# Where value products, shift rows and small operations stand in a fused cross-attention and expert kernel

## The chip, the cores and the metric

The kernel runs on one core of a Trainium2 chip. The metric is device time of one execution in microseconds; the median of the runs before the change is 220.77 us (three runs, 220.66 to 220.77).

## What is computed

Four batches of 256 tokens with 128 features attend to 512 context rows each (16 heads of 8 features, a mask over the keys, keys and values are the raw context), and a block of nine small gated networks follows, one for every token and eight experts of which two count.

```python
def _L0_xattn_ref(values, key, query, mask, W_out, b_out):
    energy = jnp.einsum('nqhd,nkhd->nhqk', q, k)
    energy = jnp.where(mask == 0, jnp.float32(-1e+20), energy)
    attn = jax.nn.softmax(energy / np.float32(np.sqrt(D)), axis=3)
    out = jnp.einsum('nhqk,nkhd->nqhd', attn, v).reshape(N, Lq, H * D)
    return out @ W_out.T + b_out
...
x = x + _L0_xattn_ref(ctx, ctx, _layernorm(x), mask, W_out, b_out)
x = x + _L0_ffn_ref(_layernorm(x), gate_w, gate_bias, w1, w2, w3, sw1, sw2, sw3)
# ffn: scores = softmax(x @ gate_w.T); top 2 of scores + bias; y = sum of silu(x@w1.T)*(x@w3.T)@w2.T * weight, + shared
```

## The kernel before

**Steps and tiles.** The attention loop has 16 steps: `n = 4 b + g`, batch b, group g of four heads. A step has four key tiles `u` of 128 keys. All engines run the same two loops, each with its own list of work, and meet by semaphores only; each engine's order is written by hand and executed in order.

**Softmax with the maximum ahead.** The row maximum of every query and head must be known before the scores are exponentiated, since the scores are made transposed (keys on partitions). So TensorE first makes plain products of queries and keys (`max_scores`, line 1099, 512 columns, two banks per tile, `c` = 0 and 1), VectorE adds the mask and takes the maximum over the keys (`row_max`, line 813, two instructions per tile), GpSimd splits the maxima into three bfloat16 parts and writes them into rows of the query operand (`shift_parts`, lines 653 to 659), TensorE turns these rows (`misc_op("shift", n)`, line 1052), and ScalarE copies them into the stacked queries (`shift_rows`, line 424). `max_scores` runs LOOK = 7 tiles ahead of the scores. From tile 1 of step 14 there is none left to make. There is one bank for each `c`: a tile's product waits until VectorE has taken the maximum of the tile before (`max_taken`).

**One tile on TensorE.** `scores_free` (wait: exponential of the tile two back; for u = 0 the shift rows), then `max_scores` c = 0, `scores` (line 1136, 256 columns), `max_scores` c = 1, `scores`, `masked` (line 1150, adds the mask by a product with the identity). ScalarE then exponentiates 1024 columns (line 487). Behind the masks come the operations that `misc_ops(n, u, "a")` names, the value products where there are some, and those that `misc_ops(n, u, "b")` names.

**Value products and output.** `values(n - 1, tiles)` (line 1165) multiplies the probabilities of the step before with the values, 16 matmuls for two key tiles; before the change behind u = 0 (tiles 0, 1) and u = 1 (tiles 2, 3). ScalarE copies the result (`pv_copy`, line 431), TensorE turns it (`transpose_out`, line 1174) ahead of u = 3, VectorE divides by the row sum (`normalize`, lines 822 and 826). The first value products of a step wait for the normalization of the step before (`on_ok`), as they share a bank. GpSimd places values of later steps (`place_v`, line 670).

**Small operations.** One bank (MISC) serves them all, and each waits until the one before it has been read (`misc_free`): `turn` (queries of the next batch, line 1044, read by ScalarE), `shift`, `oT` (turns the normalized output, line 1056, read by ScalarE), `wout` (output projection, line 1062, read by VectorE's residual, line 832, followed by statistics), `xT` (turns the normalized rows, line 1066, needs `center` of GpSimd, line 584), `gate` (line 1072, read by VectorE), `cwT`.

**GpSimd's queue** in a step: `shift_parts(n + 1)`, then by group: g = 0 statistics, centering and query parts of the next batch, values; g = 1 the low query parts, then `deviation` and `center` of the batch before, which wait for the statistics behind the residual; g = 2 values, split of keys; g = 3 split of the normalized rows, bias, values; at the end of steps 3, 5, 7, 9, 11, 13 the low half of an expert's weights (`w_low`, line 684). ScalarE makes the high half behind tile 3 of steps 2, 4, ... 12. VectorE converts masks behind tile 0 of steps 1, 3, 7 (line 788) and 2, 6, 10 (line 796), makes statistics behind tile 0 of steps 0, 4, 8, and routes in steps 12 and 14. The expert phase follows step 15.

Of the kernel before, what the change touches and what calls it, by code (L numbers as in the profile page):

```python
# [33 lines left out]
GROUPS = HEADS // GH  # L34
STEPS = B * GROUPS
# [75 lines left out]
def build(nc, x, ctxT, ctx, mask, maskT, wo, bo, gateT, gbias, ffn, cst, idb, outT, comb):  # L111
    with ExitStack() as st:
# [147 lines left out]
        def misc_ops(n, u, place):  # L260
            b, g = divmod(n, GROUPS)
            at = (g, u, place)
            ops = []
            if (u, place) == (1 if n else 2, "b") and n + 1 < STEPS:
                ops.append(("shift", n + 1))
            if b + 1 < B:
                ops += {(1, 3, "b"): [("turn", 2 * b + 2)], (3, 3, "a"): [("turn", 2 * b + 3)]}.get(at, [])
            if b:
                ops += {(1, 0, "a"): [("oT", b - 1)], (1, 1, "a"): [("wout", b - 1)], (2, 0, "b"): [("xT", b - 1)],
                        (2, 3, "a"): [("gate", b - 1)]}.get(at, [])  # L270
            if (n, u, place) == CWT0:
                ops.append(("cwT", 0))
            return ops
# [3 lines left out]
        CWT0 = (GROUPS * 3 + 3, 0, "b")  # L277
        MASKS_AT = [(1, 0), (3, 0), (7, 0)]
        TURNED_AT = [(2, 0), (6, 0), (10, 0)]
        VALUES_AT = {0: (0, 1), 1: (2, 3)}  # L280
        TURN_AT = 3
        HIGH_AT = [(2, 3), (4, 3), (6, 3), (8, 3), (10, 3), (12, 3)]
        LOW_AT = [3, 5, 7, 9, 11, 13]
        misc_all = [("turn", 0), ("turn", 1), ("shift", 0)]
# [108 lines left out]
        def _(act):  # L393
# [87 lines left out]
            for n in range(STEPS):  # L481
                for u in range(KT):
                    act.wait_ge(scored, KT * n + u + 1)
                    if n >= 2 and u == 0:
                        act.wait_ge(pv_ok, n - 1)
                    bank = 2 * (u % 2)
                    nc.scalar.activation(prob[n % 2][:, u].rearrange("p j q -> p (j q)"),  # L487
                                         ps[:, bank:bank + 2, :].rearrange("p a q -> p (a q)"),
                                         ACT.Exp, scale=SCALE).then_inc(exp_ok, 1)
                    for op in misc_ops(n, u, "a"):  # L490
                        misc_use(*op)
                    if u == max(VALUES_AT) and n:
                        pv_copy(n - 1)
                    for op in misc_ops(n, u, "b"):
                        misc_use(*op)
                    if (n, u) == ROUTE0:
                        route_exp(0)
                    if (n, u) in HIGH_AT:
                        w_high(HIGH_AT.index((n, u)))
# [62 lines left out]
        def _(pool):  # L562
# [98 lines left out]
            def place_v(n):  # L661

                b, g = divmod(n, GROUPS)
                if n >= GROUPS:
                    pool.wait_ge(pv_ok, n - GROUPS + 1)
                if n == GROUPS:
                    pool.wait_ge(v_in, 16)
                src = vN[:, KT * b:KT * b + KT, :].rearrange("p k (r c d) -> p k c r d", c=CG, d=DH)
                for c in range(CG):
                    G.tensor_copy(v_st[:, g, :, 2 * c:2 * c + 2, 0:DH], src[:, :, c, 2 * g:2 * g + 2, :]  # L670
                                  ).then_inc(v_placed, 1)
# [25 lines left out]
            for n in range(STEPS):  # L697
                b, g = divmod(n, GROUPS)
                if n + 1 < STEPS:
                    shift_parts(n + 1)  # L700
                if g == 0:
                    if b + 1 < B:
                        if b == 0:
                            pool.wait_ge(x_in, 16)
                        deviation(0, b + 1)
                        center(0, b + 1)
                        q_high(b + 1)
                    if n == 0:
                        for k in range(1, GROUPS):
                            place_v(k)  # L710
                    elif n + GROUPS - 1 < STEPS:
                        place_v(n + GROUPS - 1)
                if g == 1:
                    if b + 1 < B:
                        q_low(b + 1)
                    if b:
                        deviation(1, b - 1)
                        center(1, b - 1)
                    else:
                        G.memset(k_st[2][:].bitcast(U32), MINUS_ONES).then_inc(k_preset[2], 1)  # L720
                if g == 2:
                    for k in (n + 2, n + 3):
                        if k < STEPS:
                            place_v(k)
                    if 1 < b + 2 < B:
                        split_k(b + 2)
                if g == 3:
                    if b:
                        split_x(b - 1)
                    else:  # L730
                        G.memset(k_st[3][:].bitcast(U32), MINUS_ONES).then_inc(k_preset[3], 1)
                    add_bias(b)
                    if n + GROUPS - 1 < STEPS:
                        place_v(n + GROUPS - 1)
                for e, at in enumerate(LOW_AT):
                    if at == n:
                        w_low(e)
# [19 lines left out]
        def _(dve):  # L757
# [59 lines left out]
            def normalize(n):  # L817

                b, g = divmod(n, GROUPS)
                dve.wait_ge(pvt_ok, n + 1)  # L820
                o = ps[:, PVB, SQ:2 * SQ].rearrange("p (t j d) -> p t j d", t=QT, j=GH)
                V.reciprocal(rsum[:], o[:, :, :, SUM_ROW]).then_inc(rsum_ok, 1)
                dve.wait_ge(rsum_ok, n + 1)
                if g == 0 and b:
                    dve.wait_ge(misc_written, misc_at["oT", b - 1] + 1)
                V.tensor_tensor(o_nat[:, :, GH * g:GH * (g + 1), :], o[:, :, :, 0:DH],
                                rsum[:].unsqueeze(3).broadcast_to([P, QT, GH, DH]), ALU.mult).then_inc(on_ok, 1)
# [96 lines left out]
            for n in range(STEPS):  # L924
                b, g = divmod(n, GROUPS)
                for u in range(KT):
                    if KT * n + u + LOOK < TILES:
                        row_max(*divmod(KT * n + u + LOOK, KT))
                    if u == TURN_AT and n:
                        normalize(n - 1)  # L930
                    for op in misc_ops(n, u, "a"):
                        misc_use(*op)
                    for op in misc_ops(n, u, "b"):
                        misc_use(*op)
                    if (n, u) in TURNED_AT:
                        masks_turned(TURNED_AT.index((n, u)) + 1)
                    if (n, u) in MASKS_AT:
                        masks(MASKS_AT.index((n, u)) + 1)
                    if (g, u) == (0, 0) and b + 1 < B:
                        stats(0, b + 1)  # L940
                    if (n, u) == ROUTE0:
                        route_scores(0)
                    if (n, u) == RANKS0[0]:
                        route_bias(0)
                    if (n, u) == RANKS0[1]:
                        route_ranks()
                    if (n, u) == RANKS0[2]:
                        route_weights(0)
# [68 lines left out]
        def _(pe):  # L1017
# [214 lines left out]
            for n in range(STEPS):  # L1232
                for u in range(KT):
                    if (n, u) == (STEPS - 1, 0):
                        pe.wait_ge(max_taken, QT * GH * STEPS)
                        h1(0)
                    if u == TURN_AT and n:
                        transpose_out(n - 1)
                    scores_free(n, u)
                    if (n, u) == (0, 0):  # L1240
                        for c in range(CG):
                            scores(n, u, c)
                        masked(n, u)
                    if n == 0:
                        fill(3)
                    for c in range(CG):
                        if KT * n + u + LOOK < TILES:
                            max_scores(*divmod(KT * n + u + LOOK, KT), [c])
                        if (n, u) != (0, 0):
                            scores(n, u, 1 - c)  # L1250
                    if (n, u) != (0, 0):
                        masked(n, u)
                    for op in misc_ops(n, u, "a"):
                        misc_op(*op)
                    if u in VALUES_AT and n:
                        values(n - 1, VALUES_AT[u])
                    for op in misc_ops(n, u, "b"):
                        misc_op(*op)

# [101 lines left out]
```

## Time and profile before

| | us |
|---|---|
| median of three runs | 220.77 |
| the profiled execution | 220.63 |
| its span, first to last instruction | 218.8 |
| TensorE busy | 200.9 |
| VectorE busy | 167.1 |
| ScalarE busy | 144.9 |
| GpSimd busy | 130.6 |

The span is what the trace shows; 1.8 us of the execution lie around it. The attention loop reaches to about 131 us, the expert phase fills the rest. Times of instructions are from the start of the span. A busy TensorE is not TensorE at its peak, since ends of matmuls are modelled. The granted TensorE clock is 1.000 of full speed over the span.

### The profile page before, as it was taken

What the parts mean: (1) busy time and instruction counts of PE and PEld (TensorE: products, weight loads), DVE (VectorE), ACT (ScalarE), POOL (GpSimd) and SP (SyncE); (2) the same over time, 40 slices, a digit from 0 to 9 for tenths busy, and PEclk for the clock granted to TensorE, in tenths of its full rate; (3) what the DMA queues carried; (4) which work ended last, traced back from release to release, by engine and by line L of the source; (5) the groups of instructions that cost most, each with busy time, mean ns of one, the idle gap of its engine ahead of it and who ended that gap; (6) DMA issues with size and microseconds to landing.
All of it is one profiled execution on the core that took longest, in us unless ns stands there. A gap on an engine that the chain in (4) does not pass through costs nothing.

```text
span 218.8 us, 5605 instructions
## 1 busy us (share of the span) xinstructions
PE 200.9 (92%) x2166; PEld 125.7 (57%) x2166; DVE 167.1 (76%) x420; ACT 144.9 (66%) x181; POOL 130.6 (60%) x219
## 2 busy tenths in 40 slices
PE   1799899999999999999999999999599999999993
PEld 1464445454555545555444546786378788888871
DVE  4999988998789887987889601799975865775673
ACT  4672679888787887787977778475364456465441
POOL 6067996788897787918218500695529557657600
PEclk9999999999999999999999999999999999999999
DMA  6745992744026320030000015020042305120003
GB/s 180 233 102 106 290 344 82 188 103 147 3 70 213 86 72 3 11 112 6 3 0 3 3 18 191 21 89 0 0 148 74 137 10 168 48 82 17 0 0 96
DMA packets 14858, 18.91 MB, mean 86 GB/s; under 512 B 1456, under 2 KB 9456, under 8 KB 14832
## 3 DMA queue, kind: packets, MB, share of 16 engines
q1 hardware_dynamic: 14224, 18.17, 27.9%
q10 hardware_dynamic: 608, 0.39, 0.7%
q8 instruction: 17, 0.28, 0.6%
q14 instruction: 9, 0.07, 0.1%
HBM read 14.59 MB, written 0.56 MB: 69 GB/s over the span
## 4 chain that ended last, share of the span: by engine, by line
PE 63%; DVE 24%; DMA 4%; issue 3%; POOL 2%; ACT 2%; DVEq 0%
PE ps L1180 23%; PE ps L1165 15%; DVE junk L813 13%; PE ps L1099 8%; PE ps L1150 4%; PE ps L1136 4%; PE ps L1052 2%; PE ps L1044 2%; DMA vN<-in_ctx 2%; DVE g_p L966 2%; DVE prob L961 2%; POOL prob L746 2%; DMA prob<-comb_dram 1%; PE ps L1062 1%; DVE k_st L966 1%
## 5 line engine op out<-in xcount | busy, mean ns | idle before, releaser
L813 DVE CUSTOM_DVE_ANT_0 junk<-ps,mask_b 128x512 bf16<-128x512 f32 x128 | 82.5, 688 | 12.2 <-PE ps L1099 11.9
L487 ACT ACTIVATE prob<-ps 128x1024 f32<-128x1024 f32 x64 | 65.5, 1026 | 21.8 <-PE ps L1150 21.6
L746 POOL TENSOR_TENSOR prob<-prob 128x512 f32<-128x512 f32 x32 | 43.6, 1382 | 39.3 <-ACT prob L505 32.7
L1099 PE MATMUL ps<-k_st,q_st 51*64 51x512 bf16 x256 | 42.9, 391 | 5.5 <-DVE rmax L813 0.8
L1180 PE MATMUL ps<-xn_p,w_p 128*128 128x512 f32 x168 | 42.8, 398 | 0.2 <-DVE g_p L966 0.2
L1136 PE MATMUL ps<-q_st,k_st 51*64 51x256 bf16 x512 | 41.9, 278 | 0.0
L1180 PEld LDWEIGHTS ps<-xn_p,w_p 128*128 128x128 f32 x168 | 30.9, 188 | 7.5 <-DVE g_p L966 0.6
L1165 PE MATMUL ps<-prob,v_st 128*32 128x256 f32 x512 | 34.1, 385 | 0.2 <-ACT prob L487 0.2
L505 ACT ACTIVATE prob<-ps 128x1024 f32<-128x1024 f32 x17 | 17.5, 1028 | 17.4 <-PE ps L1180 15.5
L1099 PEld LDWEIGHTS ps<-k_st,q_st 51*64 51x64 bf16 x256 | 13.8, 104 | 25.7 <-issue 12.4
L1150 PE MATMUL ps<-mask_t,identb 64*64 64x512 bf16 x128 | 24.7, 377 | 0.0
L1150 PE MATMUL ps<-mask_s,identb 64*64 64x512 bf16 x128 | 24.7, 378 | 0.0
L1165 PEld LDWEIGHTS ps<-prob,v_st 128*32 128x32 f32 x512 | 13.5, 109 | 14.6 <-ACT prob L487 5.9
L653 POOL CAST q_wide<-rmax 128x8 bf16<-128x8 f32 x16 | 6.1, 380 | 20.4 <-DVE rmax L813 20.4
L1136 PEld LDWEIGHTS ps<-q_st,k_st 51*64 51x64 bf16 x512 | 16.3, 105 | 1.7 <-issue 1.3
L961 DVE TENSOR_TENSOR ps<-prob,ps 128x1024 f32<-128x1024 f32 x11 | 13.5, 1227 | 3.3 <-POOL prob L746 2.7
L1205 PE MATMUL ps<-identb 128*128 128x256 bf16 x48 | 8.7, 320 | 4.7 <-DMA identb<-in_idb 4.7
L1150 PEld LDWEIGHTS ps<-mask_s,identb 64*64 64x64 bf16 x128 | 12.6, 106 | 0.0
L1180 PE MATMUL ps<-g_p,w_p 128*128 128x512 f32 x42 | 11.0, 398 | 1.7 <-DVE g_p L966 1.7
L1150 PEld LDWEIGHTS ps<-mask_t,identb 64*64 64x64 bf16 x128 | 12.4, 106 | 0.0
L1180 PE MATMUL ps<-xn_p,k_st 128*128 128x512 f32 x48 | 12.3, 398 | 0.0
L966 DVE TENSOR_TENSOR g_p<-ps,g_p 128x1024 fp32r<-128x1024 f32 x6 | 7.3, 1224 | 6.1 <-ACT g_p L512 6.1
(129 smaller groups left out, 335.8 us busy)
## 6 DMA issues: line engine op xcount, KB each, us to landing
prob<-comb_dram SPq DMA_DIRECT2D x16, 256.0 KB, 3.3
w_raw<-in_ffn SPq DMA_DIRECT2D x9, 384.0 KB, 3.4
k_st<-k_part SPq DMA_DIRECT2D x36, 64.0 KB
mask_i<-in_mask SPq DMA_DIRECT2D x4, 512.0 KB, 5.6
mask_ti<-in_maskT SPq DMA_DIRECT2D x4, 512.0 KB, 5.6
mask_s<-mask_t SPq DMA_DIRECT2D x8, 128.0 KB, 3.1
vN<-in_ctx SPq DMA_DIRECT2D x1, 768.0 KB, 8.6
kT<-in_ctxT SPq DMA_DIRECT2D x1, 512.0 KB, 8.8
```

The source lines that it names most:

```text
L487: nc.scalar.activation(prob[n % 2][:, u].rearrange("p j q -> p (j q)"), ps[:, bank:bank + 2, :].rearrange("p a q -> p (a q)"), ACT.Exp, sc ...
L505: nc.scalar.activation(sil[v % 2], ps[:, H1(v):H1(v) + MT, :].rearrange("p m t -> p (m t)"), ACT.Silu).then_inc(sil_ok, 1)
L746: G.tensor_tensor(own, own, cb[k % 3], ALU.mult).then_inc(scaled_ok, 1)
L813: V.tensor_tensor_reduce(out=junk[:, c, :], in0=ps[:, max_bank(n, w, c), :], in1=mask_b[:, QT * b + t, :], scale=1.0, scalar=LOWEST, op0=A ...
L961: V.tensor_tensor(product(v), sil[v % 2], ps[:, bank:bank + MT, :].rearrange("p m t -> p (m t)"), ALU.mult).then_inc(gat_ok, 1)
L966: V.tensor_tensor(g_p[v % 2][1].rearrange("p m t -> p (m t)"), product(v), g_p[v % 2][0].bitcast(F32).rearrange("p m t -> p (m t)"), ALU.s ...
L1099: ins = T.matmul(ps[half:half + RG, max_bank(n, w, c), :], rows(q_st, b, c)[:, 2 * g + i, P * t + half:P * t + half + RG], rows(k_st, b, c ...
L1136: T.matmul(ps[half:half + RG, 2 * (u % 2) + c, SQ * i:SQ * (i + 1)], rows(k_st, b, c)[:, 2 * g + i, P * u + half:P * u + half + RG], rows( ...
L1150: ins = T.matmul(ps[half:half + RG, 2 * (u % 2) + c, :].rearrange("p (i q) -> p i q", i=2), identb[RG * c:RG * (c + 1), 0, RG * c:RG * (c ...
L1165: ins = T.matmul(ps[32 * j:32 * j + 32, PVB, 0:SQ], v_st[:, n % GROUPS, u, j, :], prob[n % 2][:, u, j, :], start=(u == 0), stop=(u == KT - 1),
L1180: ins = T.matmul(ps[:, bank, :], lhs[a], rhs[b], start=start and k == 0, stop=stop and k == 2, skip_group_check=True)
L1205: T.matmul(ps[:, PVB, 0:2 * P], identb[:, 0, :], identb[:].rearrange("p a b -> p (a b)"), start=True, stop=True)
```

## The change

Only the order on the engines changes; no instruction is added or removed. Value products go behind u = 1 and u = 3 (in the last step u = 1 and u = 2). The shift rows go behind u = 2, ahead of anything else there. The output transposes and the normalization go behind u = 0 of the next step, for step n - 2; the last step also takes n - 1 at u = 3. `oT` moves from tile 0 to behind the value products of tile 1, `wout` from tile 1 to tile 3, `xT` from tile 0 to behind the value products of tile 1. GpSimd places the values of step n + 2 in each step n from 2 to 13, at the end of its list but ahead of `w_low`.

```diff
-            if (u, place) == (1 if n else 2, "b") and n + 1 < STEPS:
+            if (u, place) == (2, "a") and n + 1 < STEPS:
                 ops.append(("shift", n + 1))
...
-                ops += {(1, 0, "a"): [("oT", b - 1)], (1, 1, "a"): [("wout", b - 1)], (2, 0, "b"): [("xT", b - 1)],
+                ops += {(1, 1, "b"): [("oT", b - 1)], (1, 3, "a"): [("wout", b - 1)], (2, 1, "b"): [("xT", b - 1)],
                         (2, 3, "a"): [("gate", b - 1)]}.get(at, [])
...
-        VALUES_AT = {0: (0, 1), 1: (2, 3)}
-        TURN_AT = 3
+        def values_at(n):
+            return {1: (0, 1), 3 if n < STEPS - 1 else 2: (2, 3)}
+        def turned_at(n, u):
+            return [k for k, at in ((n - 2, 0), (n - 1, 3 if n == STEPS - 1 else None)) if u == at and k >= 0]
@@ ScalarE @@
-                    if u == max(VALUES_AT) and n:
+                    if u == max(values_at(n)) and n:
                         pv_copy(n - 1)
@@ GpSimd @@
-                    elif n + GROUPS - 1 < STEPS:
-                        place_v(n + GROUPS - 1)
...
-                    for k in (n + 2, n + 3):
-                        if k < STEPS:
-                            place_v(k)
...
-                    if n + GROUPS - 1 < STEPS:
-                        place_v(n + GROUPS - 1)
+                if 2 <= n < STEPS - 2:
+                    place_v(n + 2)
@@ VectorE @@
-                    if u == TURN_AT and n:
-                        normalize(n - 1)
+                    for k in turned_at(n, u):
+                        normalize(k)
@@ TensorE @@
-                    if u == TURN_AT and n:
-                        transpose_out(n - 1)
                     scores_free(n, u)
...
-                    if u in VALUES_AT and n:
-                        values(n - 1, VALUES_AT[u])
+                    for k in turned_at(n, u):
+                        transpose_out(k)
+                    if u in values_at(n) and n:
+                        values(n - 1, values_at(n)[u])
```

## Rows read from the trace of the kernel before

**Rows 1.** The page: busy time (share of the span) of each engine.
```profile
PE 200.9 (92%) x2166; PEld 125.7 (57%) x2166; DVE 167.1 (76%) x420; ACT 144.9 (66%) x181; POOL 130.6 (60%) x219
```
**Rows 2.** Waits, 27 to 119 us: total us, times, longest.
```profile
PEld ps L1099 <- DVE rmax L813: 6.8, 18, 0.4
```
**Rows 3.** Timeline, TensorE, step 6: start us, duration us, engine, line, operation.
```profile
64.12 1.07 PE L1165 MATMUL ps<-prob,v_st 128*32 128x256 f32 x16
65.12 0.40 PE L1052 MATMUL ps<-identb,q_wide 128*128 128x128 bf16 x4
65.45 0.40 PE L1099 MATMUL ps<-k_st,q_st 51*64 51x512 bf16 x2
...
66.22 0.44 PE L1174 MATMUL ps<-cs,pv_sb 128*128 128x128 f32 x2
66.74 0.40 PE L1099 MATMUL ps<-k_st,q_st 51*64 51x512 bf16 x2
...
67.26 0.40 PE L1099 MATMUL ps<-k_st,q_st 51*64 51x512 bf16 x2
...
67.82 0.61 PE L1072 MATMUL ps<-gate_sb,xn 128*128 128x8 f32 x4
68.36 0.40 PE L1099 MATMUL ps<-k_st,q_st 51*64 51x512 bf16 x2
```
**Rows 4.** Timeline, VectorE, steps 5 and 6: row maxima, the first pair around a normalization.
```profile
60.62 0.69 DVE L813 CUSTOM_DVE_ANT_0 junk<-ps,mask_b 128x512 bf16<-128x512 f32 x1
...
61.64 0.69 DVE L813 CUSTOM_DVE_ANT_0 junk<-ps,mask_b 128x512 bf16<-128x512 f32 x1
...
65.89 0.69 DVE L813 CUSTOM_DVE_ANT_0 junk<-ps,mask_b 128x512 bf16<-128x512 f32 x1 [0.66 <-PE ps L1099]
...
66.51 0.69 DVE L813 CUSTOM_DVE_ANT_0 junk<-ps,mask_b 128x512 bf16<-128x512 f32 x1
```
**Rows 5.** Chain of waits, step 5: start us, length us, what.
```profile
54.22 0.37 PE ps L1056 x2
...
56.37 0.64 PE ps L1062 x4
...
60.71 0.55 PE ps L1044 x8
```
**Rows 6.** Timeline, VectorE and GpSimd: mask conversions, and the first shift part twice.
```profile
34.86 0.62 POOL L653 CAST q_wide<-rmax 128x8 bf16<-128x8 f32 x1 [1.35 <-DVE rmax L813]
...
70.09 0.69 DVE L788 TENSOR_SCALAR mask_b<-mask_i 128x1024 bf16<-128x1024 int32 x1
...
105.55 0.22 POOL L653 CAST q_wide<-rmax 128x8 bf16<-128x8 f32 x1 [1.72 <-DVE rmax L813]
```
**Rows 7.** Timeline, ScalarE, step 6: shift copy, exponential, next instruction.
```profile
65.56 0.59 ACT L424 COPY q_st<-ps 128x512 bf16<-128x512 bf16 x1
...
67.95 1.02 ACT L487 ACTIVATE prob<-ps 128x1024 f32<-128x1024 f32 x1 [0.58 <-PE ps L1150]
68.87 0.82 ACT L460 CAST w_p<-w_raw 128x768 fp32r<-128x768 f32 x1
```
**Rows 8.** Timeline: residual on VectorE and last shift part on GpSimd, steps 5/6 and 13/14.
```profile
57.31 0.42 DVE L832 TENSOR_TENSOR xs<-ps,xs 128x256 f32<-128x256 f32 x1
...
64.50 0.23 POOL L659 TENSOR_TENSOR q_wide<-s_rest,q_wide 128x8 bf16<-128x8 f32 x1
...
114.42 0.42 DVE L832 TENSOR_TENSOR xs<-ps,xs 128x256 f32<-128x256 f32 x1
...
121.06 0.28 POOL L659 TENSOR_TENSOR q_wide<-s_rest,q_wide 128x8 bf16<-128x8 f32 x1
```
**Rows 9.** Timeline, TensorE: value products of steps 14 and 15, then the last ones.
```profile
119.05 1.07 PE L1165 MATMUL ps<-prob,v_st 128*32 128x256 f32 x16
...
126.42 1.07 PE L1165 MATMUL ps<-prob,v_st 128*32 128x256 f32 x16
...
130.98 1.93 PE L1165 MATMUL ps<-prob,v_st 128*32 128x256 f32 x32 [0.20 <-ACT prob L487]
```

## The prediction

> **What bounds the kernel now.** I read the page first, then the chain of waits, then the timeline of one step of the attention loop. TensorE is busy for 92% of the span [rows 1], so the kernel looks full. But matmul ends are modelled, and the share hides short waits: between 27 and 119 us the waits view has TensorE's weight loads of the row-maximum products (line 1099) held 18 times by VectorE's row maxima [rows 2], and the timeline shows where. The reader should follow step 6 [rows 3, 4]. Its scores need row maxima that are made seven tiles ahead; each tile makes two products of 512 columns into one bank each, and VectorE must have read a bank before the next tile may write it.
>
> Four distances come out of those rows. T is the start of a tile's first row-maximum product, C the start of the second, E the end of the tile's masks, where the next kind of work starts.
> - Unheld tile: 65.45 to 66.22, E = T + 0.77 (I use 0.78).
> - Value products of two key tiles: 64.12 to 65.12, 1.00. Shift transposes 65.12 to 65.45, 0.33.
> - VectorE starts the first maximum at 65.89, T + 0.44, the second 0.62 later.
> - TensorE gets the banks back 0.85 after the start of the first maximum (65.89 to 66.74) and 0.75 after that of the second (66.51 to 67.26). The held tile ends 0.56 after C (67.26 to 67.82).
> So a tile without value products and its successor last 0.44 + 0.62 + 0.75 + 0.56 = 2.37 up to the second's masks (65.45 to 67.82 in the rows), whatever stands between them if that is under 0.5 us: VectorE sets the end, and TensorE does 1.56 of tile work in it. The output transposes (0.37, the form and size of L1056 in [rows 5]) are already hidden there.
>
> **Part 1: even spacing.** Before, tiles 0 and 1 carry value products (heavy), 2 and 3 don't (light). Step before = 2 x 1.78 + 0.33 + 2.37 = 6.26, plus any small operation behind tile 3. If one stands there (turn 0.55 [rows 5], gate 67.82 to 68.36 [rows 3]), the next tile's banks are free by then. If none does, tile 0 is held once more: second maximum of tile 3 starts at 2.35, C = 3.10, masks end 3.66 instead of 2.37 + 0.78 = 3.15, 0.51 lost: 6.77.
> After, the order is light, heavy, light, heavy: two pairs of 2.37 + 1.00 = 3.37, so 6.74. Shift and output transposes are hidden, one in each pair. But all other small operations now stand next to value products, where VectorE has long finished: they are added in full. Against before that is +0.48 (6.74 - 6.26) in the 8 steps of 1 to 13 that had an operation in the cover of tile 3 (1, 3, 5, 6, 7, 9, 10, 11) and -0.03 in the 5 others: 3.84 - 0.15 = 3.7. Step 1 inherits a head start of VectorE from step 0, two light tiles: -0.3. Sum +3.4.
>
> **Part 2: VectorE's other work moves into a light tile's shadow.** The normalization now comes behind tile 0's maxima (1.02 from maximum to maximum instead of 0.61, [rows 4]); the next maximum starts at T + 2.08, its banks are free 1.4 later, at 3.45, while TensorE is back at 3.37 and needs the second one at 3.62: nothing lost. The mask conversions and input statistics also stand behind tile 0, once beside two heavy tiles. A conversion takes 0.69 [rows 6]; like the maxima, 0.69 long and 0.61 to 0.62 from start to start [rows 4], it holds the next by some 0.60. Then tile 2's second product waits until 1.06 + 1.02 + 0.60 + 0.62 + 0.75 = 4.05 instead of 3.62; tile 3 recovers most, since its own hold is measured from tile 2: worked through, 0.15 is left in steps 3 and 7, 0.24 in step 2, 0.2 in steps 4 and 8 (statistics), 0.1 in step 12. Sum +1.0. What shares VectorE with GpSimd here is visible: GpSimd's cast at 34.86 takes 0.62 beside a mask conversion, 0.22 at 105.55 without one [rows 6].
>
> By the Trainium skill (SBUF — State Buffer, "SBUF: two separate sides") the two engines lock a shared port pair for a whole instruction, and the loser waits. The rows agree. By that rule a conversion that now meets a GpSimd instruction would wait for its rest, as long as the small GpSimd instructions of 0.22 or a part of the longer ones; over six steps that would be 1 to 3 us, an estimate from the 0.22 and 0.62 of these rows, where the sum above has 1.0.
>
> **Part 3: shift rows behind tile 2 instead of tile 1.** ScalarE copies them behind tile 2's exponential: exp starts 0.13 after E (67.82 to 67.95), the next instruction 0.92 later, and the shift copy takes 0.59 [rows 7]. With 0.15 for the semaphore (an estimate from the rows: 0.13 from the masks' end to the exponential, 0.15 more than a maximum's 0.69 until its bank is written again) the shared bank is free at E2 + 1.79. TensorE finishes tile 3's masks at E2 + 1.59 and three moved operations (projection, gate, turn) stand exactly there, ahead of the value products: they wait. In steps 5, 9, 11, 13 that is 0.2; in 3 and 7, where tile 2 ends late (part 2) and tile 3 has caught up, 0.5. Sum +1.7. Before, the copy had a whole light pair.
>
> **Part 4: the GpSimd queue.** The projection moves from tile 1 to tile 3. Behind it hang residual and statistics (VectorE), then in GpSimd's queue: deviation, centering, values of a later step, the low half of an expert weight, and only then the shift parts of the step after next. Before, residual start to the last shift part's start is 57.31 to 64.50, with its own 0.23 it ends at 64.73: 7.42; in step 13, 114.42 to 121.34, 6.92 [rows 8]. The shift transposes ran at 65.12, 0.4 after it. In step 5 after (T = 0): E1 = 2.37, value products 3.37, output transpose oT 3.74, E2 4.52, shift 4.85, C3 5.55, E3 6.11, projection 6.30 to 6.94 (0.64, [rows 5]), residual at 7.02, value products to 7.94, turn to 8.49. Shift parts come at 7.02 + 7.42 + 0.37 for the values of step 7, which now stand in this queue: 14.8, or 14.4 without the slow cast that met a mask conversion. In step 6 that is 5.9 to 6.3 behind its start, but TensorE is at the shift at about 5.0 (T2 = 3.95 with the turned masks, E2 = 5.03). So the shift starts at 6.0, its copy is out 1.2 later, gate, value products: 8.8, against 6.74 + 0.91 of small operations. +1.15 each in steps 6 and 10, sum +2.3.
>
> Step 14 has no row maxima behind tile 0 and nothing that gives the wait back. Before, from 119.05 to 126.42 [rows 9] TensorE is never held. After: tile 0's transposes end 1.15, tile 1 1.72, value products wait for the normalization until 2.28 and end 3.28, transposes of the normalized rows 3.65, tile 2 4.22, then the shift parts: 7.02 + 6.92 + 0.37 - 7.94 = 6.4, start 6.5. Tile 3 7.40, gate waits for the copy until 7.7, 8.24, value products 9.24, the first expert product of 1.5, tile 0 of step 15 at 11.37. Less 0.78: 10.6 against 7.37, +3.2.
>
> **Part 5: the last step.** Value products behind tiles 1 and 2, then transposes and normalization of step 14 stand directly ahead of the last value products, which wait for it; before they lay one tile earlier. 5.4 from tile 0's masks to the last value products against 130.98 - 126.42 = 4.56 [rows 9]: +0.9. The expert phase hangs on it entirely and moves as one piece.
>
> **Sum.** 3.4 + 1.0 + 1.7 + 2.3 + 3.2 + 0.9 = +12.5. The profiled execution took 220.63 (span 218.8, 1.8 around it); 233.1 after. It lies 0.14 below the median 220.77, so against the median 233.3. Value placements of GpSimd (0.4 each, same number, spread over steps) cost nothing except where counted: no reader is near. SyncE's queue only sees a weight load some 2 us later in steps 6 and 10, with a step or more in hand.
>
> **Unknown costs.** Whether a hold of exactly 2.37 returns behind each heavy tile: the rows before show it once per step, 13 times; taken as is. The output transposes now wait for ScalarE's copy of the bank: value products end, copy 0.13 + 0.37 later, needed at 0.78; below nothing isn't possible, above at most 0.3 (a delayed weight conversion of 0.8 lies behind it, not ahead); taken 0. The GpSimd chain may be shorter, by the slow cast (0.5) and by the wait for maxima that ended late before; or longer by port conflicts.
>
> **Rivals.**
> - Forecast, all parts: 233.3, chance 0.70.
> - The chain of part 4 isn't late (centering or the weight half run earlier than I put them): part 4 falls to the copy waits, 2.3 to 0.5 and 3.2 to 0.5: 228.8. For it: GpSimd has idle time and only 0.2 to 0.5 of the chain is certain to be serial with the maxima. Against: both ends of the 7.4 us are in the rows, twice. 0.14.
> - More waits than counted: transposes held by ScalarE's copy and conversions held by GpSimd, 0.3 to 0.4 in each of 13 steps: 233.3 + 4.5 = 237.8. 0.09.
> - Other side: even spacing does what it looks like. Place: the second row-maximum product behind each light tile. If a bank came back within 0.35 instead of 0.75, a light tile with its 0.33 or 0.37 would cover it, and all of today's holds go: 8 steps x 0.44 + 5 x 0.95 = 8.3, so 212.5, or about 217 with part 4. It decides at a return of 0.35 behind the start of the second maximum, which runs 0.62 alone; only if the pair were shifted by a lead that VectorE keeps could that be. 0.05.
> - The change has no effect (order not as written): 220.8; the order is by hand on each engine. 0.02.
>
> **How the numbers follow.** The likeliest case gives 233.3. The low end takes in most of the second case and the smaller bounds, 227; the high end half of the third, 237. About 0.2% (0.4 us) is what a measurement here can tell from no change. Faster 0.05, same 0.02, slower 0.93.
>
> **What would show it.** Step length from value product to value product 6.7 without small operations; row-maximum products held twice per step, in tiles 1 and 3, at T + 0.85 and 0.75 behind the maxima; the operation ahead of the second value products waiting for ScalarE's shift copy; in steps 6, 10 and 14 the shift transposes waiting for GpSimd line 659, by 1, 1 and over 2 us; ScalarE and VectorE idle more. Wrong would be: tile 1 or 3 not held, shift parts there before tile 2's masks end, or an expert phase of another length than before.

## The result and the profile after

The changed kernel takes 237.5 us (median of four runs, 236.66 to 240.64) against 220.77 before, ratio 1.0744, interval 1.0718 to 1.0769. The forecast was 233.3, range 227 to 237: the direction was right, and the time is 0.5 us above the range. The ratio leaves out the longest run, 240.64 us at a mean granted clock of 0.954 (the others: 236.66 to 237.72 us at 0.971 to 0.977); it is the profiled one, with a span of 238.8, so its stretches of low clock are longer than theirs.

The page after, busy times and the two lines of the slices that matter (40 slices of 6 us):

```profile
PE 213.1 (89%) x2166; PEld 130.1 (54%) x2166; DVE 168.8 (71%) x420; ACT 145.0 (61%) x181; POOL 130.6 (55%) x219
...
PE   2899899999979999979999589899969999999993
PEclk9999999999985999977999958999999999999998
```

GpSimd and ScalarE do what they did in [rows 1], VectorE 1.7 us more, but TensorE is busy for 12.2 us more with the same 2166 matmuls. That can't be waiting. The clock line says what it is: three dips, which the kernel before doesn't have (1.000 over its whole span). The windows view of the first dip, in step 6 (columns: busy us and instructions of TensorE, its loads, VectorE, ScalarE, GpSimd, then granted clock, DMA share, GB/s):

```profile
66.00:68.00 2.00, 1.83 (x30) 0.70 (x22) 1.82 (x7) 1.15 (x3) 2.00 (x4) 1.00 0.00 0
68.00:69.40 1.40, 0.01 (x1) 0.04 (x2) 0.64 (x4) 0.91 (x1) 1.17 (x6) 1.00 0.18 31
69.40:70.00 0.60, 0.60 (x14) 0.50 (x18) 0.00 (x0) 0.19 (x1) 0.52 (x2) 1.00 0.94 195
70.00:71.00 1.00, 1.00 (x17) 0.39 (x7) 0.85 (x3) 0.44 (x2) 1.00 (x1) 0.52 0.91 334
71.00:73.00 2.00, 2.00 (x16) 1.37 (x20) 0.64 (x3) 0.98 (x1) 1.86 (x4) 0.50 0.83 212
...
75.00:77.00 2.00, 2.00 (x22) 1.00 (x18) 1.81 (x8) 1.02 (x1) 1.09 (x3) 0.53 0.57 166
77.00:78.00 1.00, 1.00 (x20) 0.42 (x16) 1.00 (x3) 0.84 (x1) 0.89 (x3) 1.00 0.46 132
```

TensorE did nothing for 1.4 us and worked on for 0.6 us at the full clock; then it was granted half, the 1.2 GHz level, for some 7 us in which it was busy all the time. The Trainium skill (TensorE: Matmul & The Clock Gate, "Part 1: The HAM clock gate") says that the throttled state is the default and activity releases it. The trace fits that: the full clock came back only behind those 7 us of work. So a stop can cost more than its own length, and here it does.

The timeline of TensorE over the same place, answering to [rows 3]:

```profile
66.88 0.40 PE L1101 MATMUL ps<-k_st,q_st 51*64 51x512 bf16 x2
...
69.39 0.38 PE L1054 MATMUL ps<-identb,q_wide 128*128 128x128 bf16 x4 [1.56 <-POOL q_wide L666]
...
71.80 1.94 PE L1167 MATMUL ps<-prob,v_st 128*32 128x256 f32 x16
73.67 0.63 PE L1101 MATMUL ps<-k_st,q_st 51*64 51x512 bf16 x2
```

The shift transposes wait 1.56 us for GpSimd's last shift part, and the value products behind them take 1.94 instead of the 1.07 of [rows 3]. What kept GpSimd is in the chain of waits, answering to [rows 8]:

```profile
60.95 0.73 PE ps L1064 x4
...
61.70 0.44 DVE xs L834
...
63.34 0.72 POOL rstd L581
...
64.16 1.92 POOL xhat L591 x2
66.07 0.35 POOL v_st L677 x2
66.43 1.77 POOL w_p L691
...
69.02 0.24 POOL q_wide L666
69.26 0.14 issue
69.39 0.38 PE ps L1054 x4
```

Projection, residual, centering, values of a later step, weight half, shift parts: the queue of Part 4, link by link. The table gives steps, from a step's first value products to the next step's (before: those of tile 0; even spacing: those of tile 1); "terms" adds up the forecast's terms for the step. Columns e1 to e5 are the experiments below:

| step | before | terms | after | e1_fill | e2_wlow | e4_old_spacing | e5_shift2 |
|---|---|---|---|---|---|---|---|
| 1 | 6.81 | 7.29 | 7.30 | 7.30 | 7.30 | 6.56 | 6.56 |
| 2 | 6.77 | 6.98 | 6.86 | 6.86 | 6.86 | 6.48 | 6.48 |
| 3 | 6.81 | 7.94 | 7.80 | 7.80 | 7.80 | 6.56 | 6.56 |
| 4 | 7.13 | 6.94 | 6.91 | 6.91 | 6.91 | 6.48 | 6.84 |
| 5 | 7.45 | 8.49 | 8.38 | 8.38 | 8.38 | 8.33 | 7.20 |
| 6 | 7.17 | 8.8 | 11.52 | 8.84 | 7.86 | 10.34 | 6.92 |
| 11 | 6.81 | 7.49 | 7.38 | 7.38 | 7.37 | 8.81 | 6.56 |
| 12 | 7.14 | 6.84 | 6.74 | 6.74 | 6.75 | 6.48 | 6.84 |
| 14 | 7.37 | 10.6 | 13.62 | 10.73 | 10.60 | 13.82 | 7.77 |

In e4_old_spacing the stretch of low clock behind step 10 reaches into step 11, hence its 8.81.

### The profile page after: what moved, and what is told of

It reads as the page before. It is cut to its first block, busy times and chain, and to the rows that moved or that the text cites. A ratio compares the mean times of both kernels' runs of the same rounds, so it can differ in the third digit from the quotient of the medians.

```text
span 238.8 us, 5605 instructions
## 1 busy us (share of the span) xinstructions
PE 213.1 (89%) x2166; PEld 130.1 (54%) x2166; DVE 168.8 (71%) x420; ACT 145.0 (61%) x181; POOL 130.6 (55%) x219
## 4 chain that ended last, share of the span: by engine, by line
PE 53%; DVE 26%; POOL 9%; issue 4%; DMA 4%; ACT 2%; POOLq 0%; DVEq 0%
PE ps L1182 22%; DVE junk L815 12%; PE ps L1167 10%; PE ps L1101 7%; PE ps L1152 3%; PE ps L1138 3%; POOL xhat L591 2%; DMA vN<-in_ctx 2%; DVE g_p L968 2%; DVE prob L963 1%; POOL w_p L691 1%; POOL prob L748 1%; DMA prob<-comb_dram 1%; PE ps L1046 1%; PE ps L1054 1%
## 5 line engine op out<-in xcount | busy, mean ns | idle before, releaser
L1101 PE MATMUL ps<-k_st,q_st 51*64 51x512 bf16 x256 | 46.9, 411 | 6.0 <-DVE rmax L815 1.3
L1138 PE MATMUL ps<-q_st,k_st 51*64 51x256 bf16 x512 | 46.3, 292 | 0.0
L1182 PE MATMUL ps<-xn_p,w_p 128*128 128x512 f32 x168 | 44.1, 407 | 0.4 <-DVE g_p L968 0.4
L1167 PE MATMUL ps<-prob,v_st 128*32 128x256 f32 x512 | 36.6, 408 | 1.2 <-DVE o_nat L828 1.2
L1152 PE MATMUL ps<-mask_s,identb 64*64 64x512 bf16 x128 | 26.3, 401 | 0.0
L1152 PE MATMUL ps<-mask_t,identb 64*64 64x512 bf16 x128 | 26.2, 401 | 0.0
L660 POOL CAST q_wide<-rmax 128x8 bf16<-128x8 f32 x16 | 4.1, 259 | 28.9 <-DVE rmax L815 28.9
L1152 PEld LDWEIGHTS ps<-mask_t,identb 64*64 64x64 bf16 x128 | 13.4, 112 | 0.1
L431 ACT COPY q_st<-ps 128x512 bf16<-128x512 bf16 x16 | 9.3, 581 | 6.2 <-PE ps L1054 6.2
L824 DVE RECIPROCAL rsum<-ps 128x8 f32<-128x8 f32 x16 | 3.3, 204 | 12.8 <-PE ps L1176 12.8
```

The costliest lines, as they stand in the source:

```text
L431: nc.scalar.copy(q_st[b][:, 2 * g:2 * g + 2, :].rearrange("p r q -> p (r q)"), ps[:, MISC, 0:SQ].bitcast(BF16)).then_inc(shift_ok, 1)
L1101: ins = T.matmul(ps[half:half + RG, max_bank(n, w, c), :], rows(q_st, b, c)[:, 2 * g + i, P * t + half:P * t + half + RG], rows(k_st, b, c ...
L1138: T.matmul(ps[half:half + RG, 2 * (u % 2) + c, SQ * i:SQ * (i + 1)], rows(k_st, b, c)[:, 2 * g + i, P * u + half:P * u + half + RG], rows( ...
L1152: ins = T.matmul(ps[half:half + RG, 2 * (u % 2) + c, :].rearrange("p (i q) -> p i q", i=2), identb[RG * c:RG * (c + 1), 0, RG * c:RG * (c ...
L1167: ins = T.matmul(ps[32 * j:32 * j + 32, PVB, 0:SQ], v_st[:, n % GROUPS, u, j, :], prob[n % 2][:, u, j, :], start=(u == 0), stop=(u == KT - 1),
L1182: ins = T.matmul(ps[:, bank, :], lhs[a], rhs[b], start=start and k == 0, stop=stop and k == 2, skip_group_check=True)
```

## The experiments

Two theories on why the time is above the forecast. A: the waits are as forecast, and the clock that falls behind three of them is the rest. B: the waits themselves are longer or more than forecast, and the clock is a companion.

**e1_fill.** Matmuls nobody reads, where TensorE would stop:

```diff
                 if what == "shift":
+                    for _ in range({7: 12, 11: 12, 15: 24}.get(i, 0)):
+                        T.matmul(out[:, 0:2 * P], identb[:, 0, :], identb[:].rearrange("p a b -> p (a b)"),
+                                 start=True, stop=True)
                     pe.wait_ge(sp_ok, i + 1)
```

> The changed kernel with 12, 12 and 24 matmuls of 256 columns put ahead of the wait for the shift parts of steps 7, 11 and 15, into the small-operation bank, which the shift transposes overwrite; nothing is left out. Theory A (the late shift parts stop TensorE in steps 6, 10 and 14, and the clock that falls to half behind each stop costs the rest): the shift transposes start at the same places as in the changed kernel, the granted clock stays near 1.00, and the time falls by the cost of the clock alone, about 5 us, to about 232. Theory B (the low clock goes along with the waits and costs nothing of its own, TensorE would have waited for others anyway): within 1 us of 237.3. Theory C (extra matmuls only add work): 1 to 3 us slower.

Measured 233.15 us, ratio 1.0558 (1.0522 to 1.0594). Timeline of TensorE and windows of the same stretch (columns as above):

```profile
67.77 1.48 PE L1050 MATMUL ps<-identb 128*128 128x256 bf16 x12
69.32 0.40 PE L1057 MATMUL ps<-identb,q_wide 128*128 128x128 bf16 x4
```
```profile
67.00:69.30 2.30, 2.25 (x28) 1.36 (x24) 1.46 (x6) 1.38 (x2) 2.08 (x6) 1.00 0.01 5
69.30:71.00 1.70, 1.68 (x28) 1.24 (x29) 0.90 (x3) 1.04 (x2) 1.62 (x2) 1.00 0.86 286
```

The shift transposes start where they did (69.32 against 69.39), the clock stays at 1.00, and the three steps fall from 11.52, 11.52 and 13.62 to 8.84, 8.83 and 10.73. 48 extra matmuls make the kernel faster by 1.0744 - 1.0558, 4.1 us, where about 5 were expected. A holds and B falls. At nearly full clock (0.985 to 0.997 in its four runs) the kernel is 12.1 us above the kernel before on that chip (233.15 - 221.04); the forecast had 12.5.

**e2_wlow.** The low weight half behind the next shift parts:

```diff
                     shift_parts(n + 1)
+                for e, at in enumerate(LOW_AT):
+                    if at == n - 1:
+                        w_low(e)
...
-                for e, at in enumerate(LOW_AT):
-                    if at == n:
-                        w_low(e)
```

> The changed kernel with the low half of an expert weight moved on GpSimd behind the next step's shift parts. Theory A (the weight half is the link that makes the shift parts late): they come 1.8 us earlier; in steps 6 and 10 TensorE hardly waits (1.55 us less stop), in step 14 about 1.2 us are left of 3; the clock stays near 1.00; time about 228. Rival (the stops come from ScalarE's copy or the small-operation bank, not from GpSimd's queue): less than 2 us gained, about 236.

Measured 229.77, ratio 1.0402 (1.0370 to 1.0434). Step 6 is 7.86, 3.7 us under the changed kernel, 1.0 of it from the wait and 2.7 from the clock. Theory A was 1.8 us too low. The weight half is the link that tips steps 6 and 10. In step 14 a stop of 1.17 us remains, behind which the profile shows half the clock:

```profile
130.00:132.00 2.00, 1.89 (x28) 1.14 (x24) 0.17 (x1) 1.49 (x2) 1.92 (x3) 0.82 0.00 0
132.00:134.00 2.00, 2.00 (x11) 1.05 (x4) 0.00 (x0) 0.37 (x1) 0.89 (x2) 0.50 0.00 0
```

**e8_wlow_fill.** e2_wlow and 16 such matmuls ahead of that last wait (`{15: 16}`).

> The kernel of e2_wlow with 16 matmuls of 256 columns ahead of the wait for the last shift parts, in step 14; nothing is left out. Theory A (the 1.5 us stop left there puts the clock to half for about 4 us, which costs 2 us): granted clock 1.00, 227.9. Rival (that stretch is bound by something other than TensorE's clock): 229.8.

Measured 230.39, ratio 1.0431 (1.0402 to 1.0460), which can't be told from e2_wlow's. In the profile step 14 went from 10.60 to 9.56 with the clock at 1.00 there. But the fill, 16 matmuls in 1.76 us (129.20 to 130.96), was longer than the stop of 1.17 us that it covered, and in this profile the clock was low from about 11 to 14.5 us, in the start-up, where e2_wlow's was not; the first step begins 1 us later for it. Where the stop is small, filling it is a draw. Two of e2_wlow's four runs had 1.000 over the span without any fill.

**e3_wout_late.** The kernel before with one operation moved:

```diff
-{(1, 0, "a"): [("oT", b - 1)], (1, 1, "a"): [("wout", b - 1)], ...
+{(1, 0, "a"): [("oT", b - 1)], (1, 3, "a"): [("wout", b - 1)], ...
```

> The kernel before with the output projection alone moved from tile 1 to tile 3 of steps 5, 9 and 13. Theory A (moving the projection is what makes GpSimd's chain late, whatever the spacing of the value products): centering late by about 1.3 us and shift parts by another 1.2 in steps 6 and 10, about 3 in step 14, with the clock at half behind some of them: 229 to 235. Rival (the even spacing of the value products is the main cost): within 2 us of 220.8.

Measured 233.5, ratio 1.0573 (1.0513 to 1.0632). The move of the projection alone costs three quarters of what the whole change costs. Chain of waits in steps 5 and 6:

```profile
60.99 0.42 DVE xs L832
...
63.45 1.92 POOL xhat L584 x2
65.37 0.14 issue
65.51 0.41 PE ps L1066 x2
...
66.69 1.67 PE ps L1165 x16
```

Here TensorE already stops at the turn of the normalized rows, which needs the centering; steps 5, 6 and 14 take 8.24, 10.24 and 13.31 instead of 7.45, 7.17 and 7.37, while steps 1 to 4 are unchanged.

**e4_old_spacing.** The changed kernel with value products, output transposes and normalization where they were (`values_at` gives `{0: (0, 1), 1: (2, 3)}`, `turned_at` gives n - 1 at u = 3).

> The changed kernel with value products, output transposes and normalization back where the kernel before has them, all else as changed. Theory A (spacing costs 3.4 + 1.0 us at full clock, the GpSimd chain stays late by 2 to 2.4 us in steps 6 and 10): 232 to 236. Rival (spacing is the main cost, 10 us or more): 222 to 227.

Measured 234.33, in Theory A's range; the runs go from 229.28 at a mean clock of 0.984 to 234.79 at 0.954. The steps are sharper: only the spacing differs between this column and "after", and in steps 1 to 4, where nothing is late, the even spacing costs 0.74, 0.38, 1.24 and 0.43 us. Step 3 has all three of the forecast's parts, step 2 no small operation. The column holds something the forecast didn't say: steps 1 to 4 are shorter than before, 6.56 and 6.48 against 6.81 and 6.77. Moving the shift rows is good by itself.

**e5_shift2.** So that alone, on the kernel before:

```diff
-            if (u, place) == (1 if n else 2, "b") and n + 1 < STEPS:
+            if (u, place) == (2, "a") and n + 1 < STEPS:
```

> The kernel before with the shift rows alone moved, from behind tile 1 to behind tile 2. Theory A (the pair of tiles without value products hides 0.33 us more, as the steps of e4_old_spacing show with 6.48 and 6.56 us against 6.77 and 6.81): 13 steps x 0.25 to 0.33 us less, 216.8 to 217.7. Rival (ScalarE's later copy holds the gate and turn operations behind tile 3 and the next step's scores, as Part 3 of the prediction says, and takes it back): 220 to 221.

Measured 217.97, ratio 0.9872 (0.9854 to 0.9891), 1.3% faster than the kernel before and just above Theory A's 217.7. Timeline of TensorE, step 6, against [rows 3]:

```profile
63.90 0.40 PE L1099 MATMUL ps<-k_st,q_st 51*64 51x512 bf16 x2
...
64.68 0.40 PE L1052 MATMUL ps<-identb,q_wide 128*128 128x128 bf16 x4
64.91 0.39 PE L1174 MATMUL ps<-cs,pv_sb 128*128 128x128 f32 x2
65.23 0.40 PE L1099 MATMUL ps<-k_st,q_st 51*64 51x512 bf16 x2
65.71 0.40 PE L1099 MATMUL ps<-k_st,q_st 51*64 51x512 bf16 x2
...
66.35 0.61 PE L1072 MATMUL ps<-gate_sb,xn 128*128 128x8 f32 x4
```

Shift and output transposes both fit into the pair of tiles that VectorE sets: 63.90 to 66.35 is 2.45 with both, against 2.37 with one. The 0.08 more is most likely the gate's wait for ScalarE's copy. Step 14, without row maxima, hides nothing and pays the copy: 7.77 against 7.37.

This kernel's profile also has a stretch of low clock, in the expert phase, behind a wait that every version has there. Timeline and window of e5_shift2, then those of the kernel before:

```profile
151.70 2.67 PE L1180 MATMUL ps<-g_p,w_p 128*128 128x512 f32 x6 [1.81 <-DVE g_p L966]
152.00:155.00 3.00, 2.95 (x8) 1.85 (x7) 2.93 (x4) 0.17 (x1) 2.21 (x2) 0.51 0.00 0
```
```profile
154.63 1.67 PE L1180 MATMUL ps<-g_p,w_p 128*128 128x512 f32 x6 [1.67 <-DVE g_p L966]
154.60:157.00 2.40, 1.67 (x6) 1.05 (x6) 2.33 (x3) 0.00 (x0) 2.40 (x2) 1.00 0.00 0
```

After nearly the same stop the clock fell in one profile and stayed in the other.

**e9_best.** e5_shift2 with step 14's shift rows left behind tile 1:

```diff
+            if (u, place) == ((1, "b") if n == STEPS - 2 else (2, "a")) and n + 1 < STEPS:
```

> The kernel of e5_shift2 with the shift rows of step 14 left behind tile 1, where no row maxima follow and nothing is hidden. Theory A (in step 14 the gate operation waits for ScalarE's shift copy, 7.77 us from step 14 to 15 against 7.37 before): 7.37 again, 0.4 us less than e5_shift2, 217.5. Rival (the 0.4 us come from elsewhere in the step): 217.9, step unchanged.

Measured 217.68, ratio 0.9855 (0.9839 to 0.9872); step 14 is 7.37 again. Three microseconds faster than before, with one condition changed. Against e5_shift2 the intervals overlap; the step says it, the time doesn't.

**e7_shift1.** The opposite on the changed side: e2_wlow with the shift rows back behind tile 1.

> The kernel of e2_wlow with the shift rows back behind tile 1. Theory A (moving them hid 0.33 us per step and cost 0.2 to 0.4 us of waiting for ScalarE's copy where an operation stands ahead of the value products of tile 3): steps 2, 4, 8 and 12 longer by 0.33, steps 3 and 7 unchanged, steps 6 and 10 longer by about 0.9 since the shift parts are wanted earlier: 233 to 234. Rival (the waits for the copy cost more than was hidden): 228 or less.

Measured 243.83, ratio 1.1031 (1.1002 to 1.1061): the right sign, but 10 us more than theory A. Steps 2, 3 and 12 are 7.23, 7.78 and 7.07, within 0.1 of it; steps 4 and 8 rise by 0.17 and 0.16, half of what it says. Step 5 is 9.41 instead of 8.38, and steps 9 and 13 rise by the same 1.0:

```profile
59.21 0.38 PE L1054 MATMUL ps<-identb,q_wide 128*128 128x128 bf16 x4
60.27 0.44 PE L1058 MATMUL ps<-cs,o_nat 128*128 128x128 f32 x2 [0.68 <-ACT q_st L431]
```

Two small operations now stand directly behind each other in the one bank: the second waits until ScalarE has copied the first. The same happens to the turn of the normalized rows in steps 6 and 10, which then also carries the late shift parts (9.83 each instead of 7.86). Steps 1 to 13 together are 8.7 us longer than e2_wlow's, at a granted clock of 1.00, so most of what Theory A lacked is waits. Step 14 adds 4.1 (14.70 against 10.60): its shift transposes wait longer, and behind them the clock was half for 10 us, against 3.4 in e2_wlow's profile. Timeline of TensorE there:

```profile
138.10 0.38 PE L1054 MATMUL ps<-identb,q_wide 128*128 128x128 bf16 x4 [2.10 <-POOL q_wide L666]
139.16 0.69 PE L1068 MATMUL ps<-cs,xhat 128*128 128x128 f32 x2 [0.68 <-ACT q_st L431]
```

The table of orders has to be read for neighbours in a bank, not only for cover.

**e6_masks1.** e2_wlow with the six mask conversions behind tile 1 (`MASKS_AT`, `TURNED_AT` with 1 for 0).

> The kernel of e2_wlow with the six mask conversions of VectorE behind tile 1 (which has value products in this order) instead of tile 0. Theory A (a conversion behind tile 0 delays the next tile's maxima and so TensorE): steps 3 and 7 fall from 7.80 to 7.38 us, step 2 from 6.86 to 6.74, steps 6 and 10 from 7.86 to about 7.65; 1.3 us less than e2_wlow, 228.4. Rival (conversions are covered by the value products either way): 229.8, steps unchanged.

Measured 231.24, ratio 1.0426 (1.0370 to 1.0483), where Theory A had 228.4; the interval overlaps e2_wlow's, so the time alone decides nothing. Step 7 fell to 7.41 from 7.80 as forecast, step 6 to 7.73 from 7.86, but steps 1 and 3 rose, from 7.30 to 7.56 and from 7.80 to 8.57. Timeline in step 3, GpSimd, VectorE, TensorE:

```profile
43.10 1.80 POOL L736 MEMSET k_st<- 128x2048 uint32 x1
43.52 1.92 DVE L790 TENSOR_SCALAR mask_b<-mask_i 128x1024 bf16<-128x1024 int32 x1
...
46.20 0.40 PE L1101 MATMUL ps<-k_st,q_st 51*64 51x512 bf16 x2 [1.39 <-DVE rmax L815]
```

The conversion takes 1.92 instead of 0.69 [rows 6] (1.10 in step 1): it starts inside a memset of GpSimd that ends at 44.90, and ends 0.54 behind it, and TensorE then waits 1.39 us for a maximum. That is the shared pair of ports of the Trainium skill (SBUF — State Buffer, "SBUF: two separate sides"), and the trace agrees: the loser waits for the whole instruction. So the delay of Part 2 is real (step 7), and moving a conversion can buy a worse one. The theory that conversions are covered by value products either way falls with step 7.

## Why the prediction was right and wrong

- **Part 1, even spacing.** Right: 6.74 for a step without small operations, measured 6.74 in step 12 (6.86 in step 2, with its conversion); 7.29 for a step with a turn, 7.30. TensorE is held behind maxima in tiles 1 and 3, 31 times in the waits view between 26 and 133 us instead of 18 [rows 2].
- **Part 2.** Step 4 forecast 6.94, measured 6.91; step 2 6.98 and 6.86. Mis-sized by about 0.1. The higher estimate by the Trainium skill's rule (SBUF — State Buffer, "SBUF: two separate sides") wasn't needed in this order, but e6_masks1 shows that the rule works in a neighbouring one.
- **Part 3.** The waits for the copy are there and a little shorter than forecast: step 3 is 7.80 against 7.94. (The listed waits add up to 1.8; the sum took 1.7.) But the part gave only their cost: in the old spacing the same move is the change's one good part, 0.24 to 0.30 us less in each step from 1 to 13 (e5_shift2).
- **Part 4.** The shift transposes of step 6 were forecast at 6.0 behind its start; measured 69.39 - 63.14 = 6.25 (its start is 62.59 + 0.55, the turn's end). The wait itself was longer, 1.56 us against 1, since TensorE came to it at 4.62 and not at 5.0: the holds by the turned masks didn't show in this step. At full clock the steps are 8.84 and 10.73 against 8.8 and 10.6. e3_wout_late and e2_wlow show the cause to be the projection's place and the weight half in GpSimd's queue.
- **Part 5.** From tile 0's masks in step 15 (their end, 145.62) to the last value products (150.94) 5.32, forecast 5.4.
- **The sum is the step that failed.** It adds 12.5 to the profiled execution "at" durations that were all read at a granted clock of 1.000, and Part 4 prices what follows a stop (gate 0.54, value products 1.00) by those rows; behind the stop of step 6 the two took 0.95 and 1.87. Behind the stops of steps 6, 10 and 14 the clock was half for about 7 us each in the profile, and these steps took 2.7, 2.7 and 2.9 us more than in e1_fill; 0.4 of it came back in step 7 (7.38 against 7.80), where the delay of Part 2 didn't appear behind the late step. At full clock the sum holds (12.1 measured in e1_fill); the 4.1 us on top are the clock, in runs where it averaged 0.97. That is less than in the profile: an average of 0.971 to 0.977 over 235 us is 11 to 14 us at half clock, two such stretches instead of three (an estimate from these numbers). The prediction has no rival for it and names no clock among the unknown costs; its slow rival (237.8) had the size by other waits, which weren't there.

## What to carry to other kernels

When a forecast contains a new stop of TensorE, price it twice: its length, and the clock that may fall behind it, for which the rows of an undisturbed trace hold no number. A slot next to an engine's wait is the scarce thing in a schedule: spread the light tiles apart and each hides only one small operation, keep them together and move the small operations in. And an operation that is moved takes the whole queue behind it along, here GpSimd's, down to a weight split that nobody was waiting for.

## What was not expected of the hardware

Behind a stop of 1.56 us the chip halved the granted clock for some 7 us of full work, and matmuls without use in the stop prevented it: 48 of them are worth 4.1 us. The low stretches are not the same from run to run (mean clock 0.954 to 0.977 for the same kernel), so a kernel with such stops also scatters: 236.66 to 240.64, and 229.28 to 234.79 for e4_old_spacing, against 220.59 to 221.81 in all 25 runs of the kernel before. What exactly decides between a stop that is followed by a fall and one that isn't stays open, and its length alone doesn't: 1.56 us in step 6 and 1.81 us in e5_shift2's expert phase were followed by one, 1.67 us in the expert phase of the kernel before was not, and two of e2_wlow's runs show 1.000.
